# Convolution gates on one core: units one step later, a store moved, SyncE's loop turned elsewhere, a copy ahead of the row sums

## Chip, cores and metric

The kernel runs on 1 core of one Trainium2 chip. The metric is device time in microseconds (us). SyncE (SP) and ScalarE (ACT) issue most DMAs; TensorE (PE), VectorE (DVE), ScalarE and GpSimd (POOL) compute.

## What is computed

The input x is (64, 256, 56, 56) in float32, seen as 8 batches of 8 time frames of 256 channels. It is normalised in groups of 8 channels. Four branches follow, each along another axis (channel, time, row, column): a maximum and a mean along that axis, a 3x3x3 convolution of these two planes, a normalisation over all of the result, and a sigmoid.

```
def _branch(x5, w, g, b, axis):
    y = jnp.moveaxis(x5, axis, 1)
    p = jnp.stack([y.max(axis=1), y.mean(axis=1)], axis=1)
    z = lax.conv_general_dilated(p, w, (1, 1, 1), [(1, 1)] * 3)
    mu = z.mean()
    var = ((z - mu) ** 2).mean()
    z = (z - mu) * lax.rsqrt(var + EPS) * g + b
    return x5 * jnp.moveaxis(jax.nn.sigmoid(z), 1, axis)
...
out = x + 0.25 * (y1 + y2 + y3 + y4)     # branches of the normalised x
```

Since mu and var run over everything, no gate is known before the last convolution: the kernel goes over x twice.

## The kernel before

**Pass 1** goes over 8 batches of 16 steps (STEPS). A tile is one time frame of one half of the channels (128 partitions x 3136 pixels): tiles 0 to 7 are the lower half g = 0, tiles 8 to 15 the upper half g = 1. Four slots hold tiles. In step i:

- SyncE loads tile i+1 (L597) once the slot's tile of four steps ago has been read by all (free_slot, L444 to L449). Then, for step i+1, it issues the input DMAs of the convolution units (units_in, L476 and L483).
- TensorE sums tile i into a strip (L1282), works on tile i-2 (L1291, L1301), takes the group mean (L1314, L1315), runs the first unit of the step (L1257), takes the variance (L1320), and then runs the step's second unit, if there is one.
- ScalarE reads the strip (L868) and the mean (L875), squares (L883), normalises tile i-1 in place (L896), forms the row sums of tile i-2 in pieces (L848), empties the PSUM bank of the step's unit (L807, L808 or L819), and takes the root for tile i (L915). The second unit of a step is emptied early in the next step.
- VectorE works on tile i-2: maximum of its two halves (L1077), running maximum over time (L1081, not for tiles 0 and 8), a further fold (L1090), the reciprocal for tile i-1 (L1096, in front of which it needs ScalarE's root), then reductions (L1099 to L1131). GpSimd sums tile i-2.

For the first tile of each half (t2 = 0) the running maximum is started by ScalarE's copy of the tile into TACC (L910). It is read by L1081 of the tile after it, one step later.

**Units.** Each batch has 20 large units ("2", 16 of them, and "34", 4) and 2 small ones ("1"). A unit needs planes that the batch stored to DRAM: the lower half's in step 10, the upper half's in step 2 of the next batch (L615, L617). So the 8 units of the lower channels stand in steps -3 (that is 13) and on, and the 14 upper ones begin at step SECOND. units_of_entry spreads them evenly:

```
    steps = [FIRST + q * (SECOND - FIRST) // len(low) for q in range(len(low))]
    steps += [SECOND + q * (STEPS + FIRST - SECOND) // len(high) for q in range(len(high))]
```

A "2" unit may load its input only when TensorE is done with the "2" unit two before it, a "34" unit when the "34" before it is done (L469). The small units also read p1_d and s1_d, the channel maxima and channel sums; these are stored by p1_store (1 DMA) and s1_store (7 DMAs, L517).

**Loops.** Every engine runs batch 0 unrolled, a hardware loop (Fori) over batches 1 to 7, and a last part that drains. SyncE's loop turns (L659) behind step 15, in front of the loads of tiles 0 and 1 of the next batch.

**Pass 2** loads x again, builds the gates and writes the result. The change doesn't touch it.

Of the kernel before, what the change touches and what calls it, by code (L numbers as in the profile page):

```python
# [27 lines left out]
STEPS = HALVES * T  # L28
# [4 lines left out]
SLOTS = 4  # L33
# [4 lines left out]
DFROM = AROWS + PROWS  # L38


FIRST, SECOND = -3, 3

# [65 lines left out]
def build(nc, x, w_str, w_sr, w_trh, w_trw, gamma, beta, k_sq, k_mask, k_mask1, k_kind, k_gate, k_sel, out):  # L110
    B = x.shape[0] // T
# [7 lines left out]
    with ctx:  # L119
        def sem(name):  # L120
            return ctx.enter_context(nc.semaphore(name))
# [35 lines left out]
        V = take(SLOTS, HW)  # L157
# [20 lines left out]
        TACC = take(2, HW)  # L178
# [91 lines left out]
        t_maxed = sem("t_maxed")  # L270
# [29 lines left out]
        s1_out = sem("s1_out")  # L300
# [32 lines left out]
        def at(b, i):  # L333

            return b * STEPS + i
# [32 lines left out]
        def q_of(kind, u):  # L368
            return units.index((kind, u))
# [4 lines left out]
        def stat_of(kind, u):  # L374

            return by_dve.index((kind, u))
# [129 lines left out]
        def p1_store(e, queue, up):  # L506

            queue.wait_ge(cb_up, (e + 1) * T)
            queue.dma_start(p1_d[e, 1:T + 1, :].rearrange("t (k i) -> k t i", i=SQ32),
                         CB[0:NSQ].rearrange("p (t i) -> p t i", i=SQ32)).then_inc(up, 16)  # L510

        def s1_store(e, queue, up):

            queue.wait_ge(cs_up, e + 1)
            for ch in range(CHUNKS):
                row = ch % 4 * COLS + ch // 4 * T
                queue.dma_start(s1_d[e, 1:T + 1, ch * CH:(ch + 1) * CH], CS[row:row + T]).then_inc(up, 16)  # L517
# [31 lines left out]
        def _(sp):  # L549
# [20 lines left out]
            def units_in(b, i):  # L570

                for e, q, kind, u in placed(b, i) if i < STEPS else placed(b + 1, 0):
                    unit_in(e, kind, u, sp)

            def step1(b, i, first, last):
                if i + 1 == FIRST % STEPS and not last:


                    if not first:
                        sp.wait_ge(unit_mm, b * NU - sum(k >= i for k in unit_step))  # L580
                    sp.wait_ge(p2_out[0], (b + 1) * 16)
                    sp.wait_ge(p34_out[0], (b + 1) * 16)
                    sp.wait_ge(pads_out, PADS)
                    assert all(units[q][0] == "1" for q in range(NU) if unit_step[q] >= i)
                if i == SECOND and not first:
                    sp.wait_ge(p34_out[1], b * 16)
                if i + 1 == unit_step[q_of("1", 0)] and not first:

                    sp.wait_ge(s1_out, b * 16 * CHUNKS)
                    sp.wait_ge(p1_out, b * 16)  # L590

                for k in () if last else (0, 1) if i == 0 else (i + 1,) if i + 1 < STEPS else ():
                    slot, n = k % SLOTS, at(b, k)
                    if not (first and k < SLOTS):

                        free_slot(sp, n - SLOTS + 1)
                    sp.dma_start(V[:, slot, :], xt[b, k // T, k % T]).then_inc(x_in[slot], 16)  # L597
                if first and i == 0:
                    for dst, src in small:
                        sp.dma_start(dst, src).then_inc(consts_in, 16)  # L600
                if first and i == 2:
                    pads()
                if i + 1 != SECOND:
                    units_in(b, i + 1)

                g = {T + 2: 0, 2: 1}.get(i)
                if (g == 0 and not last) or (g == 1 and not first):
                    e = b if g == 0 else b - 1
                    n = at(e, T * (g + 1))
                    sp.wait_ge(sums_up, n)  # L610
                    sp.wait_ge(maxes_up, n)
                    sp.wait_ge(w_summed, n)
                    sp.wait_ge(t_rows_up, e * HALVES + g + 1)
                    sp.wait_ge(rm_up, n)
                    sp.dma_start(p2_d[e, 1 + P * g:1 + P * (g + 1), :],  # L615
                                 PLN.rearrange("p k n -> p (k n)")).then_inc(p2_out[g], 16)
                    sp.dma_start(p34_d[e, 1 + P * g:1 + P * (g + 1), :],  # L617
                                 P34[:, g]).then_inc(p34_out[g], 16)
                    sp.dma_start(st_d[e, g], RM[:, g].rearrange("p a n -> p (a n)")).then_inc(st_out[g], 16)

                if i == SECOND + 1 and not first:
                    p1_store(b - 1, sp, p1_out)
                if i + 1 == SECOND and not first and not last:
                    s1_store(b - 1, sp, s1_out)
                    sp.wait_ge(pads_out, PADS)
                    sp.wait_ge(p2_out[1], b * 16)
                    sp.wait_ge(p34_out[1], b * 16)
                    units_in(b, SECOND)
# [25 lines left out]
                            sp.wait_ge(unit_out, e * NU + first_high + number + 1)  # L654
                            sp.dma_start(V[:, k, :], xt[0, 0, k]).then_inc(y_in[k], 16)

            for i in range(STEPS):
                step1(0, i, True, False)
            with sp.Fori(1, B) as b:  # L659
                for i in range(STEPS):  # L660
                    step1(b, i, False, False)
            for i in range(SECOND):
                step1(B, i, False, True)
            end()


# [123 lines left out]
        def _(act):  # L790
            def unit(e, q, kind, u):

                act.wait_ge(unit_mm, e * NU + q + 1)
                src = PS[:, CONV + q % 2, :]
                ring = RING[kind]
                outs = {"2": z2_out, "34": z34_out, "1": z1_out}[kind]
                per = COUNT[kind] // ring
                fresh = at_end(e, kind, u) and not (kind == "34" and u == old[kind])
                if fresh:
                    act.wait_ge(p34_out[0], B * 16)  # L800
                    act.wait_ge(p34_out[1], B * 16)
                else:
                    act.wait_ge(outs[u % ring], (e * per + u // ring) * 16)
                dst = unit_output(e, kind, u)
                if kind == "2":
                    src = src[:, 0:CB2 * N2]
                    nc.scalar.activation(dst, src, ACT.Copy, accum_out=S2[:, 0, e, u:u + 1])  # L807
                    nc.scalar.activation(JUNK3[:, q % 2, :], src, ACT.Square,  # L808
                                         accum_out=S2[:, 1, e, u:u + 1]).then_inc(unit_out, 1)
                    return  # L810
                if not fresh:
                    before = stat_of(kind, u - ring) + 1 if u >= ring else 0
                    act.wait_ge(unit_stat, e * NSTAT + before)
                if kind == "34":
                    dst = dst.rearrange("p (k s n) -> p s k n", s=2, n=N34)
                    src = src[:, 0:CB34 * 2 * N34].rearrange("p (s k n) -> p s k n", s=2, n=N34)
                else:
                    dst, src = dst[0:H], src[0:H, 0:T // 2 * W]
                nc.scalar.copy(dst, src).then_inc(unit_out, 1)  # L819
# [3 lines left out]
            def step1(b, i, first, last):  # L823
# [7 lines left out]
                tile_here = lagged(i, 2, first, last)  # L831
                if tile_here:
                    j2, m2 = (i - 2) % STEPS, at(b, i - 2)
                    g2, t2 = j2 // T, j2 % T
                    sums = pooled(g2, 1, t2, 1)

                def rows(lo, hi):

                    if not tile_here:
                        return  # L840
                    if lo == 0:
                        act.wait_ge(v_up, m2 + 1)
                        if not (first and i == 2):
                            act.wait_ge(w_summed, m2)
                        if t2 == 0 and not first:
                            act.wait_ge(p34_out[g2], b * 16)
                    for h in range(lo, hi):
                        ins = nc.scalar.activation(JUNK2[:, h, :], V[:, j2 % SLOTS, h * W:(h + 1) * W], ACT.Copy,  # L848
                                                   accum_out=sums[:, column(h):column(h) + 1])
                    if hi == AROWS:  # L850
                        ins.then_inc(w_summed, 1)
# [7 lines left out]
                rows(0, 2)  # L859
                for e, q, kind, u in late(b, i):  # L860
                    unit(e, q, kind, u)
                rows(2, 5)
                if not last:

# [34 lines left out]
                if tile_here and t2 == T - 1:  # L899
# [4 lines left out]
                            ins = nc.scalar.copy(dims(PLN, PL2 + r * PLANE2 + half * W // 2, (2 * W, 2), (W, 2), (2, ACROSS), (1, 2)),  # L904
                                                 dims(PS[:, TSUM, :], r * W + half * 2, (512, 2), (QO * W, 2), (QO, ACROSS), (1, 2)))
                    ins.then_inc(t_rows_up, 1)
                if tile_here and t2 == 0:
                    if not (first and j2 == 0):
                        act.wait_ge(t_maxed, m2)
                    nc.scalar.copy(TACC[:, 0], V[:, j2 % SLOTS, :]).then_inc(t_maxed, 1)  # L910
                for e, q, kind, u in place(b, i, 0):
                    unit(e, q, kind, u)
                if not last:
# [516 lines left out]
```

## Time and profile before

| what | value |
|---|---|
| median of 3 runs | 3413.65 us (3410.15 to 3418.41) |
| profiled execution | 3431.83 us, its span 3430.0 us |
| pass 1 with its drain | about 2.3 ms of the span |
| busy share of the span | VectorE 89%, TensorE 80%, ScalarE 71%, GpSimd 43% |
| VectorE's time from tile 0 of batch 5 to tile 0 of batch 6 | 264.2 us |

Batches 1 to 7 of pass 1 repeat one pattern, so one batch is read closely and the rest through sums. A time in the trace is counted from the start of the span. Batch 5 begins on VectorE (tile 0) at 1376.7 us.

### The profile page before, as it was taken

The page shows a single profiled execution, that of the slowest core. Times are in us where ns is not written, and L with a number is a line of the kernel's source. Part 1 is how long each engine was busy: PE and PEld are TensorE (multiplying, and loading weights), DVE is VectorE, ACT ScalarE, POOL GpSimd, SP SyncE. Part 2 cuts the span into 40 slices and gives each one's busy share as a digit, 9 for nine tenths or more (in the row PEclk, how much of TensorE's full clock was granted, in tenths as well). Part 3 has the DMA queues.
Part 4 walks back from the last instruction along what each step waited for, and adds up shares of the span by engine and source line. Part 5 has one row for each costly group of instructions (what it writes and reads, how often), then busy time and mean ns, then how long its engine had stood idle before and what let it go on. Part 6 is the DMA issues. An engine that isn't in the chain of part 4 may idle for free.

```text
span 3430.0 us, 46712 instructions
## 1 busy us (share of the span) xinstructions
PE 2748.3 (80%) x12388; PEld 1757.3 (51%) x12388; DVE 3050.3 (89%) x2850; ACT 2451.3 (71%) x6285; POOL 1481.9 (43%) x1297
## 2 busy tenths in 40 slices
PE   6788998999999999899899899557676566665565
PEld 4565776676676676676676676233333222222222
DVE  6999899899899899899899899239998888887888
ACT  4677677676777676786777777138887777776777
POOL 2697676677576676676676676400000000000000
PEclk8889999999999999999999999778888888888888
DMA  3256766675675775776775775688999999999998
GB/s 126 99 192 196 207 224 207 193 237 188 214 232 173 221 245 175 233 223 188 224 235 169 233 225 156 169 284 354 421 417 414 389 379 378 385 387 385 362 385 362
DMA packets 231866, 899.19 MB, mean 262 GB/s; under 512 B 80281, under 2 KB 141885, under 8 KB 176117
## 3 DMA queue, kind: packets, MB, share of 16 engines
q1 hardware_dynamic: 157205, 857.13, 70.0%
q10 hardware_dynamic: 72672, 36.25, 3.9%
q0 software_dynamic: 1712, 2.79, 0.5%
q8 instruction: 91, 1.49, 0.2%
q14 instruction: 186, 1.52, 0.2%
HBM read 575.64 MB, written 320.43 MB: 261 GB/s over the span
## 4 chain that ended last, share of the span: by engine, by line
POOL 30%; issue 23%; DMA 18%; ACT 8%; DVE 7%; PE 2%; SPq 2%; POOLq 1%; ACTq 0%; DVEq 0%
POOL S L743 10%; DMA S<-z_d 9%; DMA out<-S 7%; POOL S L756 6%; POOL S L752 5%; ACT S L950 3%; POOL S L749 3%; POOL S L771 3%; ACT S L925 2%; ACT S L975 2%; POOL S L766 2%; DVE S L1203 2%; PE PS L1363 2%; SPq L476 1%; DVE S L1127 1%
## 5 line engine op out<-in xcount | busy, mean ns | idle before, releaser
L1363 PE MATMUL PS<-S 112*128 112x448 bf16 (+1 forms) x2688 | 686.6, 412 | 409.9 <-DVE S L1203 404.0
L1257 PE MATMUL PS<-S 120*128 120x392 f32 (+3 forms) x2304 | 749.3, 477 | 71.5 <-DMA S<-p_d 70.6
L1282 PE MATMUL PS<-S 128*128 128x224 f32 x3584 | 753.9, 371 | 63.9 <-DMA S<-x 36.6
L1282 PEld LDWEIGHTS PS<-S 128*128 128x128 f32 x3584 | 710.4, 201 | 86.0 <-issue 50.8
L743 POOL TENSOR_TENSOR S<-S 128x2240 f32<-128x2240 f32 x96 | 476.2, 4960 | 502.3 <-DVE S L1090 500.5
L1363 PEld LDWEIGHTS PS<-S 112*128 112x128 bf16 (+1 forms) x2688 | 275.2, 110 | 767.0 <-DVE S L1203 462.9
L1257 PEld LDWEIGHTS PS<-S 120*128 120x128 f32 x2304 | 434.9, 194 | 301.5 <-issue 293.2
L848 ACT ACTIVATE S<-S 128x56 bf16<-128x56 f32 x2048 | 482.4, 238 | 63.0 <-issue 61.8
L1208 DVE SCALAR_TENSOR_TENSOR S<-S 128x3136 f32<-128x3136 f32 x128 | 446.1, 3485 | 44.2 <-ACT S L950 40.0
L1203 DVE TENSOR_TENSOR S<-PS,S 128x1344 f32<-128x1344 f32 (+1 forms) x384 | 454.6, 1237 | 10.4 <-PE PS L1363 10.3
L1099 DVE TENSOR_REDUCE S<-S 128x28 f32<-128x1568 f32 x256 | 442.2, 1767 | 0.0
L1127 DVE TRANSPOSE_TENSOR_REDUCE S<-S 128x98 f32<-128x3136 f32 x128 | 439.1, 3431 | 0.0
L975 ACT ACTIVATE S<-S 128x3136 f32<-128x3136 f32 x128 | 370.7, 2896 | 88.0 <-DVE S L1208 88.0
L848 ACT ACTIVATION_READ_ACCUMULATOR S<-S 128x1 f32 x2048 | 387.1, 189 | 0.1
L950 ACT ACTIVATE S<-S 128x3136 f32<-128x3136 f32 x128 | 382.7, 2990 | 2.2 <-issue 2.2
L896 ACT ACTIVATE S<-S 128x3136 f32<-128x3136 f32 x128 | 382.7, 2990 | 0.0
L883 ACT ACTIVATE S<-S 128x3136 bf16<-128x3136 f32 x128 | 371.4, 2902 | 15.2 <-issue 15.1
L1081 DVE TENSOR_TENSOR S<-S 128x3136 f32<-128x3136 f32 x96 | 329.7, 3434 | 9.5 <-ACT S L910 9.5
L1077 DVE TENSOR_TENSOR S<-S 128x1568 f32<-128x1568 f32 x128 | 231.6, 1810 | 86.8 <-ACT S L896 70.7
L756 POOL TENSOR_TENSOR S<-S 128x392 f32<-128x392 f32 (+2 forms) x384 | 267.1, 695 | 30.1
L925 ACT ACTIVATE S<-S 128x112 f32<-128x112 f32 (+2 forms) x193 | 161.2, 987 | 162.8 <-DMA S<-z_d 162.7
L752 POOL TENSOR_TENSOR S<-S 128x784 f32<-128x784 f32 x128 | 238.0, 1859 | 0.0
(116 smaller groups left out, 2867.0 us busy)
## 6 DMA issues: line engine op xcount, KB each, us to landing
S<-x SPq DMA_DIRECT2D x256, 1568.0 KB, 10.9
out<-S SPq DMA_DIRECT2D x128, 1568.0 KB, 17.6
S<-p_d SPq DMA_DIRECT2D x768, 122.5 KB
p_d<-S SPq DMA_DIRECT2D x16, 3360.0 KB, 10.4
z_d<-S ACTq DMA_DIRECT2D x128, 196.0 KB, 7.5
S<-z_d SPq DMA_DIRECT2D x16, 1568.0 KB, 22.8
S<-p_d SPq DMA_DIRECT2D x174, 140.0 KB
p_d<-S SPq DMA_DIRECT2D x16, 1344.0 KB, 14.0
```

What stands on the lines that cost most here:

```text
L743: nc.gpsimd.tensor_tensor(TACC[:, 1, TROWS * W:HW], TACC[:, 1, TROWS * W:HW], v[:, TROWS * W:HW], ALU.add).then_inc(t_summed, 1)
L756: nc.gpsimd.tensor_tensor(WT[:, :, 0:left], WT[:, :, 0:left], WT[:, :, left:2 * left], ALU.add).then_inc(w_tree, 1)
L848: ins = nc.scalar.activation(JUNK2[:, h, :], V[:, j2 % SLOTS, h * W:(h + 1) * W], ACT.Copy, accum_out=sums[:, column(h):column(h) + 1])
L950: nc.scalar.activation(v, v, ACT.Identity, scale=R4[:, g8, t8:t8 + 1], bias=NM4[:, g8, t8:t8 + 1]).then_inc(xm_up, 1)
L975: nc.scalar.activation(v, v, ACT.Identity, scale=1.0, bias=PM[:, g9, t9:t9 + 1]).then_inc(done, 1)
L1099: nc.vector.tensor_reduce(half_of(pooled(g, 0, t, 1), e), dims(v, 2 * e * W, (QO * W, DOWN), (W, 2), (1, W)), AX.X, ALU.max)
L1127: nc.vector.tensor_reduce(cx, v.rearrange("p (k i) -> p k i", i=SQ32), AX.X, ALU.max, apply_transpose=True).then_inc(maxed, 1)
L1203: nc.vector.tensor_tensor(AB[:, cols].rearrange("p (n c) -> p n c", c=CH), PS[:, bank:bank + nb, 0:CH], G2F[g][:, cols].rearrange("p (n c) ...
L1208: nc.vector.scalar_tensor_tensor(out=v, in0=AB, scalar=IR4[:, g, t:t + 1], in1=v, op0=ALU.add, op1=ALU.mult).then_inc(scaled, 1)
L1257: last = nc.tensor.matmul(dst, band_[:, tap, :], src, start=(number == 0), stop=(number == TAPS - 1), skip_group_check=True)
L1282: ins = nc.tensor.matmul(PS[:, HSUM, 0:HB], IDN, V[:, i % SLOTS, ch * HB:(ch + 1) * HB], start=(ch == 0), stop=(ch == HW // HB - 1))
L1363: ins = nc.tensor.matmul(dst, GT[0:k, j % 2, s, :], SELR[0:k, j % ROWS, cols], start=(s == 0), stop=(s == 2))
```

## The change

SECOND goes from 3 to 4. s1_store, which stood behind the store of the upper planes in step 2, stands in step 6 (SECOND + 2). p1_store moves from step 4 to step 5, since it goes with SECOND. SyncE's step is split into tile_in (the tile's load) and behind_tile (all else), and its loop now turns between the two in step 14, behind the load of tile 15. ScalarE's copy into TACC moves from the end of its step to between the first two row sums and the next three.

```
-FIRST, SECOND = -3, 3
+FIRST, SECOND = -3, 4
...
                 if i == SECOND + 1 and not first:
                     p1_store(b - 1, sp, p1_out)
+                if i == SECOND + 2 and not first:
+                    s1_store(b - 1, sp, s1_out)
                 if i + 1 == SECOND and not first and not last:
-                    s1_store(b - 1, sp, s1_out)
                     sp.wait_ge(pads_out, PADS)
...
-            for i in range(STEPS):
-                step1(0, i, True, False)
+            turn = STEPS - 2
+            for i in range(turn + 1):
+                tile_in(0, i, True, False)
+                if i < turn:
+                    behind_tile(0, i, True, False)
             with sp.Fori(1, B) as b:
-                for i in range(STEPS):
-                    step1(b, i, False, False)
+                for i in range(turn, STEPS):
+                    if i > turn:
+                        tile_in(b - 1, i, False, False)
+                    behind_tile(b - 1, i, False, False)
+                for i in range(turn + 1):
+                    tile_in(b, i, False, False)
+                    if i < turn:
+                        behind_tile(b, i, False, False)
...
                 rows(0, 2)
                 for e, q, kind, u in late(b, i):
                     unit(e, q, kind, u)
+                if tile_here and t2 == 0:
+                    if not (first and j2 == 0):
+                        act.wait_ge(t_maxed, m2)
+                    nc.scalar.copy(TACC[:, 0], V[:, j2 % SLOTS, :]).then_inc(t_maxed, 1)
                 rows(2, 5)
...
-                if tile_here and t2 == 0:
-                    if not (first and j2 == 0):
-                        act.wait_ge(t_maxed, m2)
-                    nc.scalar.copy(TACC[:, 0], V[:, j2 % SLOTS, :]).then_inc(t_maxed, 1)
```

By the formula above, the steps that hold two units were 13, 0, 3, 5, 8 and 10, and are now 13, 4, 5, 7, 9 and 11. All other steps hold one. Step 5 held "34" then "2" and now holds "2" then "34". Step 11 now holds a "34" and a small unit.

SyncE, in the loop, steps 2 and 3 before: behind the state of the upper half (st_d) come the seven DMAs of the channel sums (s_d), and then the waits for the stored planes in front of the first upper unit's input (S<-p_d).

```order
84 L619 ISA
85 L619 DMA st_d<-S 128x24
86 L517 ISA [waits cs_up]
87 L517 DMA s_d<-S 8x448
```

```order
98 L517 ISA
99 L517 DMA s_d<-S 8x448
100 L469 REGISTER_ALU [waits p34_out1,p2_out1,pads_out]
101 L476 ISA [waits unit_mm]
102 L476 DMA S<-p_d 20x2x784
```

The same place after:

```order
117 L621 ISA
118 L621 DMA st_d<-S 128x24
119 L444 ISA
120 L597 ISA [waits t_maxed,w_summed,maxed,t_mm,t_summed,w_tree]
121 L597 DMA S<-x 128x3136
122 L469 REGISTER_ALU [waits p34_out1,p2_out1,pads_out]
123 L476 ISA [waits unit_mm]
124 L476 DMA S<-p_d 20x2x784
```

The load of tile 4 (L597) now goes ahead of the wait for the planes, and the channel sums are gone from here. They come back in step 6, behind the inputs of the two units of step 7 and ahead of the load of tile 8 (after):

```order
223 L476 ISA
224 L476 DMA S<-p_d 20x2x784
225 L517 DMA s_d<-S 8x448 [waits cs_up]
226 L517 ISA
```

```order
237 L517 DMA s_d<-S 8x448
238 L444 ISA
239 L597 ISA [waits t_maxed,w_summed,maxed,t_mm,t_summed,w_tree]
240 L597 DMA S<-x 128x3136
241 L469 REGISTER_ALU
242 L483 ISA [waits unit_mm]
243 L483 DMA S<-p_d 20x8x224
```

ScalarE, step 2 of the loop, before: the copy (L910, 128x3136) is behind the normalising activation (L896).

```order
259 L848 ACTIVATE S<-S 128x56
260 L883 ACTIVATE S<-S 128x3136
261 L848 ACTIVATE S<-S 128x56 x2
262 L890 ACTIVATE S<-S 128x1
263 L848 ACTIVATE S<-S 128x56 x2
264 L896 ACTIVATE S<-S 128x3136
265 L848 ACTIVATE S<-S 128x56 x4
266 L910 COPY S<-S 128x3136
```

After, the copy (L882) is in front of the read of the strip (L889, which was L868):

```order
247 L497 DMA z_d<-S 128x2x196
248 L865 ACTIVATE S<-S 128x56 x2
249 L882 COPY S<-S 128x3136
250 L865 ACTIVATE S<-S 128x56 x3
251 L886 REGISTER_ALU
252 L889 ACTIVATE S<-PS 128x224
```

The same copy stands the same way in step 10, for tile 8.

## Rows read from the trace of the kernel before

**Rows 1.** The page: busy time; the loads of x, KB and median us to landing.

```profile
PE 2748.3 (80%) x12388; PEld 1757.3 (51%) x12388; DVE 3050.3 (89%) x2850; ACT 2451.3 (71%) x6285; POOL 1481.9 (43%) x1297
...
S<-x SPq DMA_DIRECT2D x256, 1568.0 KB, 10.9
```

**Rows 2.** Waits of VectorE, whole span: us in total, times, longest us.

```profile
DVE S L1061 <- DMA S<-k_sel: 84.6, 1, 84.6
DVE S L1077 <- ACT S L896: 70.7, 12, 10.1
...
DVE S L1077 <- issue: 10.3, 6, 2.5
...
DVE S L1081 <- ACT S L910: 9.5, 6, 1.8
```

**Rows 3.** Waits of VectorE, 280 to 340 us, then 340 to 2100 us.

```profile
DVE S L1077 <- ACT S L896: 5.6, 3, 2.2
...
DVE S L1077 <- ACT S L896: 59.6, 8, 10.1
```

**Rows 4.** Windows: batch 5; two stretches of it. Busy us by engine, clock, DMA.

```profile
1376.70:1640.90 264.20, 247.75 (x1164) 174.45 (x1164) 252.20 (x247) 195.18 (x732) 182.95 (x158) 0.97 0.69 212
...
1403.30:1409.40 6.10, 6.10 (x15) 3.37 (x15) 6.00 (x5) 2.27 (x9) 5.40 (x8) 0.71 1.03 235
1409.40:1480.00 70.60, 70.60 (x337) 49.97 (x338) 62.73 (x54) 50.77 (x202) 45.96 (x36) 1.00 0.70 200
```

**Rows 5.** Timeline of VectorE, tiles 1 to 4 of batch 5.

```profile
1389.58 1.79 DVE L1077 TENSOR_TENSOR S<-S 128x1568 f32<-128x1568 f32 x1
1393.20 3.42 DVE L1081 TENSOR_TENSOR S<-S 128x3136 f32<-128x3136 f32 x1 [1.83 <-ACT S L910]
...
1430.64 1.79 DVE L1077 TENSOR_TENSOR S<-S 128x1568 f32<-128x1568 f32 x1 [7.55 <-ACT S L896]
1446.45 1.79 DVE L1077 TENSOR_TENSOR S<-S 128x1568 f32<-128x1568 f32 x1
```

**Rows 6.** Timeline of TensorE, steps 3 to 7 of batch 5.

```profile
1403.30 6.10 PE L1257 MATMUL PS<-S 120*128 120x392 f32 x12 [5.99 <-DMA S<-p_d]
1409.37 4.47 PE L1257 MATMUL PS<-S 120*128 120x392 f32 x12
...
1427.12 5.54 PE L1282 MATMUL PS<-S 128*128 128x224 f32 x28
...
1445.36 5.46 PE L1282 MATMUL PS<-S 128*128 128x224 f32 x28
...
1458.81 5.54 PE L1282 MATMUL PS<-S 128*128 128x224 f32 x28
```

**Rows 7.** Timeline of SyncE's DMA issues, steps 2 and 3 of batch 5.

```profile
1383.66 8.64 SPq L517 DMA_DIRECT2D s_d<-S  x7
1396.16 5.59 SPq L476 DMA_DIRECT2D S<-p_d  x12
1402.22 0.36 SPq L597 DMA_DIRECT2D S<-x  x1
```

**Rows 8.** Timeline of ScalarE, batch 5: the copy, and two normalising activations.

```profile
1390.37 2.80 ACT L910 COPY S<-S 128x3136 f32<-128x3136 f32 x1
...
1427.62 2.98 ACT L896 ACTIVATE S<-S 128x3136 f32<-128x3136 f32 x1
...
1459.31 2.99 ACT L896 ACTIVATE S<-S 128x3136 f32<-128x3136 f32 x1
```

**Rows 9.** Timelines at the turn of the loops: SyncE, then TensorE.

```profile
1308.49 0.36 SPq L597 DMA_DIRECT2D S<-x  x1
...
1317.97 3.11 SPq L476 DMA_DIRECT2D S<-p_d  x6
1328.12 0.36 SPq L597 DMA_DIRECT2D S<-x  x1
...
1336.43 1.11 PE L1282 MATMUL PS<-S 128*128 128x224 f32 x2 [5.09 <-issue]
```

More of the change, by code:

```diff
@@ L573, in units_in, with tile_in @@
                     unit_in(e, kind, u, sp)
-            def step1(b, i, first, last):
+            def tile_in(b, i, first, last):
                 if i + 1 == FIRST % STEPS and not last:
@@ L597, in step1, with behind_tile @@
                     sp.dma_start(V[:, slot, :], xt[b, k // T, k % T]).then_inc(x_in[slot], 16)
+            def behind_tile(b, i, first, last):
                 if first and i == 0:
@@ L655, in end @@
                             sp.dma_start(V[:, k, :], xt[0, 0, k]).then_inc(y_in[k], 16)
-            for i in range(STEPS):
-                step1(0, i, True, False)
-            with sp.Fori(1, B) as b:
-                for i in range(STEPS):
-                    step1(b, i, False, False)
+            turn = STEPS - 2
[3 more added lines that the diff above has]
+                    behind_tile(0, i, True, False)
+            with sp.Fori(1, B) as b:
+                for i in range(turn, STEPS):
[6 more added lines that the diff above has]
+                        behind_tile(b, i, False, False)
+            for i in range(turn, STEPS):
+                if i > turn:
+                    tile_in(B - 1, i, False, False)
+                behind_tile(B - 1, i, False, False)
             for i in range(SECOND):
-                step1(B, i, False, True)
+                tile_in(B, i, False, True)
+                behind_tile(B, i, False, True)
             end()
```

## The prediction

> **What bounds the kernel now.** I read the page first, for where the time goes: VectorE is busy 89% of the span, TensorE, second, 80% [rows 1]. Then the windows, for one batch: batch 5 takes 264.2 us, and VectorE is busy in 252.2 of them, TensorE in 247.8, ScalarE in 195.2 [rows 4]. So VectorE bounds pass 1, TensorE is only 4.4 us behind it, and what can be won is VectorE's idle time. The view of waits says what that is. Over the span, VectorE waits 70.7 us in 12 times for ScalarE's normalised tile (L1077 behind L896), 9.5 us in 6 times for ScalarE's copy (L1081 behind L910), and 10.3 us in 6 times at its own loop turn, which is put down to issue [rows 2]. The largest single wait, 84.6 us for k_sel, lies in the drain between the passes [rows 2].
>
> The timelines show why. At tile 3 of batch 5 VectorE idles 7.55 us [rows 5]; of the 70.7 us, 59.6 us lie between 340 and 2100 us in 8 waits, up to 10.1 us long [rows 3]; one in each of batches 1 to 7 is that at tile 3, and these seven make 59.3 us. Followed back: the normalising of tile 3 starts only at 1427.62 and ends at 1430.60, when VectorE resumes [rows 5, 8]. In step 3 TensorE sat idle 5.99 us in front of the first upper unit, for its input [rows 6]. That input was issued at 1396.16, behind the seven DMAs of the channel sums, 8.64 us [rows 7], and the wait for the planes to land. The load of tile 4 stands behind it as well, at 1402.22 [rows 7]. Everything in step 3 that comes behind the unit (variance, root, and step 4's strip, mean and normalising) is late by this wait.
>
> **The change, part by part.** *Units from step 4.* The planes are stored in step 2 as before, but needed a step later. Step 3 keeps one unit, a lower one whose planes have been out since step 10 of the batch before. Without the idle 5.99 us its unit starts at 1403.30 - 5.99 = 1397.3; at 4.47 us, as the unit behind it took [rows 6], and 0.1 us for the variance (my estimate), step 4 begins at 1401.9. The planes land by about 1396 (that is when the input could be issued), the twelve input DMAs take 5.6 us [rows 7], so they are out at 1402. The last of them were out at 1401.7 before, and TensorE's two units ran from 1403.30 without a second stop [rows 6, 7], so an input lands within 2 to 5 us. TensorE wants it in step 4 only behind strip, sums and mean, some 9 us into the step (13.45 us of a step with one unit, less the unit's 4.47 [rows 6]), at 1411. The input is early by 4 us or more, and the wait goes.
>
> Where does it go? TensorE's steps cost 18.2 us with two units (1427.12 to 1445.36) and 13.45 with one (1445.36 to 1458.81) [rows 6]; 6 of 16 steps have two, before and after, which makes 244 us in a batch, against VectorE's 252.2. But they now bunch: steps 4, 5, 7 and 9. From the start of a strip to the end of normalising the tile before it are 16.9 us (1445.36 to 1459.31 + 2.99) [rows 6, 8]. VectorE needs 15.8 us a tile (1430.64 to 1446.45) [rows 5]. So VectorE gets to tile 3 at 1389.58 + 2 x 15.8 = 1421.2, and it is ready at 1401.9 + 16.9 = 1418.8: slack 2.4 us. From there to tile 9 TensorE needs 4 x 18.2 + 2 x 13.45 = 99.7 us. VectorE needs 6 x 15.8 = 94.8, less 3.4 because tile 8 has no running maximum (L1081, 3.42 us, [rows 5]), plus some 2.4 for statistics and the eight small maxima of tile 7 (my estimate from the spacing of its tiles): 93.8. TensorE loses 5.9 us against it, so a wait of 3.5 us would be left at tile 9. Against this stands that step 0 has one unit less, so TensorE is 4.5 us earlier there. How much of that reaches step 3 depends on the waits for slots and on ScalarE: bounds 0 and 4.5 us, giving a wait of 3.5 or none. I take some 3 us as carried, since in steps 1 to 3 neither engine waits for a tile's load in this trace for long, and a left wait of 0.5 us.
>
> *Sums stored in step 6.* Their seven DMAs now stand behind the input of the second unit of step 7, which waits for the unit of step 6, and ahead of tile 8's load. By the same timing step 6 begins at 1435 to 1438, its unit ends 13.5 us later, the six input DMAs take 3 us, and the sums 8.64 us at the old price [rows 7]. The load of tile 8 would go out at about 1460 to 1463 and land some 11 us later at the page's median [rows 1], less where it is quick, at 1467 to 1474; TensorE begins step 8 at 1467 to 1470. The old price was paid right behind the store of the planes on the same queue, so it may be less here; the other DMAs of this queue cost 0.47 us each (5.59 us for 12, [rows 7]), which makes 3.3 us, and then nothing is late. Bounds 0 and 5 us a batch; I take 1.0, nearer to the cheap row, because no large store precedes it now. p1_store is one DMA and costs nothing, hidden in SyncE's wait for a slot.
>
> *SyncE's turn.* Before, the last input DMAs of step 15 end at 1321.1 and tile 0's load goes out at 1328.1 [rows 9]: some 6.6 us of turn. It isn't shortened, only moved behind tile 15's load (1308.49). The inputs of step 15 then start near 1315.4, are out at 1318.2 and landed by 1323. TensorE can't begin step 15 before tile 15 has landed, some 7 to 11 us behind 1308.49, and wants the unit 9 us later, at 1325 or after. That is early by 2 us or more, and this cover is what the edit spends; without it each us late would be one of TensorE's, not yet of VectorE's. Tile 0's load gets some 2 to 3 us earlier. TensorE's first strip, though, started at 1336.43 after 5.09 us of issue [rows 9], its own turn, which stays. I cost this at nothing; at most it returns 3 us in a batch, which would be slack.
>
> *The copy.* It takes 2.80 us at 1390.37 and ends 0.03 us in front of L1081 [rows 5, 8]. Ahead of the row sums it is done some 14 us sooner, so the 9.5 us [rows 2] go. It delays the strip's read, mean, squares and normalising of that step by up to 2.80 us, against VectorE's slack at tile 1; there step 0's missing unit pays. In step 10 ScalarE begins earlier relative to TensorE, for step 9 has two units now. Bounds 0 and 2.8 us twice a batch; I take 0.
>
> **A rule weighed.** After its 5.99 us of idle TensorE was granted 0.71 for the next 6.1 us, between its two levels of 1.2 and 2.4 GHz, and then 1.00; the unit took 6.10 us, not 4.47 [rows 4, 6]. By this row, no idle stretch, no slow unit, as my sum has it. The Trainium skill, "TensorE: Matmul & The Clock Gate", Part 1, says the same with the other sign: half rate is the default state and activity releases it, so the shorter waits for VectorE that steps 1 to 3 now have, with one unit each, could bring it back. One such slow unit is 1.63 us in a batch by the row, 11 us in all, and the time would be 3361 by that rule.
>
> **The sum.** Removed: 59.3 us at tile 3 of seven batches, 9.5 us for the copy [rows 2], and 3.4 us of the 5.6 us that VectorE waits around the start of batch 1 [rows 3], together 72.2 us. The 2.2 us left of that wait are for tile 15 of batch 0, and the rest of the 70.7 us are for the first tile of all; both stay. Left or new: 7 x (0.5 + 1.0) = 10.5 us. Net 61.7 us. The drain and pass 2 keep their order. The profiled execution took 3431.83 us, 18 above the median of the runs; the saving is in waits that repeat in every batch, so I take it off the median: 3413.65 - 61.7 = 3352. The profiled execution should then read about 3370.
>
> **The rivals.** *Forecast*: the waits go, up to 4 us a batch come back: 3341 to 3369. Chance 0.60.
>
> *The wait comes back at tiles 5 to 9*, from bunched units and the late load of tile 8 together: 3.5 + 5 us a batch at the worst bounds, 4 to 8 taken: 3370 to 3397. For it: TensorE has but 4.4 us less to do than VectorE [rows 4]. Chance 0.21.
>
> *The same stall a step later*: the upper input is late in step 4 as it was in step 3. It would take 9 us more than the rows show; the time would be within 7 us of 3413.65. Chance 0.04.
>
> *Slower*: SyncE, which issues in order, sits in front of the second input of step 7 until TensorE's unit of step 6 is done, and tile 8's load waits behind it and the seven stores. Its own delay moves step 8, the next slots and the next loads. It decides from 72.2 / 7 = 10.3 us a batch, that is if stores and wait hold the load some 12 us beyond my times. Stores at twice their old price do that: 8.6 us on top of 5, less 2, makes 9 to 12 us, and 3413 to 3425. Against it: nothing large is on the queue then. Chance 0.08.
>
> *More than summed*: also VectorE's 10.3 us of issue shrink [rows 2] and nothing comes back: 3331 to 3341. Chance 0.07.
>
> **The numbers.** This kernel's measurement tells some 0.2% (7 us) from no change. Faster by more: 0.60 + 0.21 + 0.07 = 0.88; within: 0.04; slower: 0.08. The range, 3336 to 3388, takes in the forecast, two thirds of the returning wait and half of the larger gain. The predicted time is 3352.
>
> **What would show it.** Right: the wait at tile 3 is gone in every batch, VectorE's wait for the copy near zero, a batch takes 253 to 256 us, TensorE doesn't idle for S<-p_d in the loop, and the sums take well under 8.64 us. Wrong: a new wait of VectorE behind L896's successor at tiles 5, 7 or 9; TensorE idle for S<-x in step 8; or for S<-p_d in step 15 behind SyncE's turn.

## The result and the profile after

The changed kernel takes 3397.47 us (median of 12 runs, 3387.41 to 3405.05), the kernel before 3417.12 us over its 12 runs. The ratio is 0.9936, 95% interval 0.9923 to 0.9948: faster by 0.6%, some 22 us, where 62 were forecast. The time lies above the range of 3336 to 3388. The profiled execution took 3396.0 us, 36 less than the one before. Of these, 24.6 us lie in pass 1 (from VectorE's tile 0 of batch 0 to tile 15 of batch 7: 2104.8 us before, 2080.2 after). Most of the rest, 12.4 us, lies behind that tile (1279.2 us before, 1266.8 after); in the other kernels below, whose pass 2 is the same, this part took 1262 to 1278 us. So pass 1 is what is to be explained.

In the changed file the lines have moved: L1077 is now L1094, L1081 is L1098, L896 is L917, L868 is L889, L1282 is L1299, L1257 is L1274, and the copy L910 is L882. L597 is still the load of a tile.

VectorE's waits, whole span:

```profile
DVE S L1078 <- DMA S<-k_sel: 82.9, 1, 82.9
...
DVE S L1094 <- ACT S L917: 62.2, 29, 5.7
...
DVE S L1094 <- issue: 8.9, 6, 1.7
```

The same from 340 to 2100 us:

```profile
DVE S L1094 <- ACT S L917: 56.5, 28, 3.0
```

There is no row for the copy any more: the 9.5 us of [rows 2] are gone. The wait for the normalised tile, though, was 59.6 us in 8 times [rows 3] and is 56.5 us in 28. One long wait in each of seven batches, at tile 3, became four short ones: at tile 3 (15.9 us in all), tile 4 (18.6), tile 5 (12.0) and tile 9 (10.0). Here they are in batch 5, on VectorE's timeline:

```profile
1406.27 1.79 DVE L1094 TENSOR_TENSOR S<-S 128x1568 f32<-128x1568 f32 x1 [0.55 <-ACT S L917]
...
1424.66 1.79 DVE L1094 TENSOR_TENSOR S<-S 128x1568 f32<-128x1568 f32 x1 [2.67 <-ACT S L917]
...
1442.64 1.79 DVE L1094 TENSOR_TENSOR S<-S 128x1568 f32<-128x1568 f32 x1 [1.69 <-ACT S L917]
...
1505.60 1.79 DVE L1094 TENSOR_TENSOR S<-S 128x1568 f32<-128x1568 f32 x1 [1.41 <-ACT S L917]
```

Batch 5 is the mildest at tile 3; the others wait up to 3.0 us there. The windows (batch 5, batch 4, then TensorE's first 8.5 us of step 4 of batch 5 and the 43.3 us behind them) show that VectorE's own work is as before [rows 4]:

```profile
1361.20:1621.70 260.50, 246.87 (x1165) 174.83 (x1164) 252.12 (x248) 194.32 (x730) 172.56 (x158) 0.98 0.69 215
1098.50:1361.20 262.70, 248.04 (x1165) 175.79 (x1164) 251.96 (x247) 194.37 (x730) 172.44 (x158) 0.97 0.69 213
1388.20:1396.70 8.50, 8.47 (x42) 6.81 (x42) 8.40 (x8) 0.91 (x6) 3.87 (x7) 0.82 0.96 247
1396.70:1440.00 43.30, 43.30 (x194) 29.97 (x192) 40.08 (x36) 29.29 (x108) 27.77 (x24) 1.00 0.68 186
```

What holds step 4 back is on TensorE's timeline, from the end of step 3 to the start of step 7 of batch 5:

```profile
1380.75 0.28 PE L1337 MATMUL PS<-S 128*128 128x1 f32 x2
1388.22 7.01 PE L1299 MATMUL PS<-S 128*128 128x224 f32 x28 [7.19 <-DMA S<-x]
...
1398.77 4.47 PE L1274 MATMUL PS<-S 120*128 120x392 f32 x12
1403.08 0.28 PE L1337 MATMUL PS<-S 128*128 128x1 f32 x2
1403.22 4.47 PE L1274 MATMUL PS<-S 120*128 120x392 f32 x12
1407.52 5.46 PE L1299 MATMUL PS<-S 128*128 128x224 f32 x28
...
1425.68 5.46 PE L1299 MATMUL PS<-S 128*128 128x224 f32 x28
...
1439.12 1.19 PE L1299 MATMUL PS<-S 128*128 128x224 f32 x5
```

The 5.99 us of idle for the unit's input [rows 6] are gone. In their place stand 7.19 us for the tile. TensorE's waits from 340 to 2100 us, before and then after, say the same of the other batches:

```profile
PE PS L1257 <- DMA S<-p_d: 46.5, 8, 9.1
...
PE PS L1299 <- DMA S<-x: 53.9, 15, 8.8
```

In front of step 4 the idle time is 6.3 to 8.8 us in the seven batches, 7.85 on the mean. SyncE's issues and the DMA view of the same stretch (us to landing) say why:

```profile
1365.45 0.38 SPq L617 DMA_DIRECT2D p_d<-S  x1
1366.01 0.37 SPq L619 DMA_DIRECT2D p_d<-S  x1
...
1372.67 0.35 SPq L597 DMA_DIRECT2D S<-x  x1
1383.15 5.58 SPq L476 DMA_DIRECT2D S<-p_d  x12
...
1442.04 3.10 SPq L517 DMA_DIRECT2D s_d<-S  x7
```

```profile
p_d<-S SPq DMA_DIRECT2D x1, 3360.0 KB, 13.8
S<-x SPq DMA_DIRECT2D x1, 1568.0 KB, 15.5
```

Tile 4's load used to be issued at 1402.22 [rows 7], 25.5 us behind VectorE's tile 0 and behind the wait for the stored planes, so that these had always landed first; it landed 10.7 us later. Now it is issued as soon as its slot is free, 11.5 us behind tile 0 and 7.2 us behind the issue of 4.7 MB of stores, and lands 15.5 us later, at 1388.2 (15.2 to 17.1 us later in the seven batches). TensorE had been ready since 1381.0.

### The profile page after: what moved, and what is told of

Same layout as the page of the kernel before. It is cut to its first block, busy times and chain, and to the rows that moved or that the text cites. A ratio compares the mean times of both kernels' runs of the same rounds, so it can differ in the third digit from the quotient of the medians.

```text
span 3394.2 us, 46712 instructions
## 1 busy us (share of the span) xinstructions
PE 2742.0 (81%) x12388; PEld 1759.8 (52%) x12388; DVE 3049.0 (90%) x2850; ACT 2448.2 (72%) x6285; POOL 1431.4 (42%) x1297
## 4 chain that ended last, share of the span: by engine, by line
DVE 28%; PE 26%; DMA 21%; issue 13%; ACT 10%; ACTq 1%; SPq 1%; POOL 0%; DVEq 0%; POOLq 0%
PE PS L1274 10%; DMA S<-z_d 9%; PE PS L1299 9%; DVE S L1144 7%; DMA out<-S 7%; DVE S L1116 6%; ACT S L967 3%; DMA S<-x 3%; DVE S L1148 3%; ACT S L942 3%; PE PS L1318 2%; ACT S L992 2%; PE PS L1308 2%; DVE S L1220 2%; DVE S L1127 2%
## 5 line engine op out<-in xcount | busy, mean ns | idle before, releaser
L1299 PE MATMUL PS<-S 128*128 128x224 f32 x3584 | 763.9, 374 | 104.1 <-DMA S<-x 69.7
L1299 PEld LDWEIGHTS PS<-S 128*128 128x128 f32 x3584 | 716.8, 203 | 129.4 <-DMA S<-x 74.2
L1274 PE MATMUL PS<-S 120*128 120x392 f32 (+3 forms) x2304 | 733.1, 470 | 22.0 <-DMA S<-p_d 20.0
L1274 PEld LDWEIGHTS PS<-S 120*128 120x128 f32 x2304 | 427.6, 191 | 242.7 <-issue 235.9
L1225 DVE SCALAR_TENSOR_TENSOR S<-S 128x3136 f32<-128x3136 f32 x128 | 446.0, 3485 | 44.5 <-ACT S L967 40.2
L1220 DVE TENSOR_TENSOR S<-PS,S 128x1344 f32<-128x1344 f32 (+1 forms) x384 | 454.9, 1238 | 12.4 <-PE PS L1380 12.2
L917 ACT ACTIVATE S<-S 128x3136 f32<-128x3136 f32 x128 | 382.6, 2989 | 0.0
L1098 DVE TENSOR_TENSOR S<-S 128x3136 f32<-128x3136 f32 x96 | 329.6, 3433 | 0.0
L1094 DVE TENSOR_TENSOR S<-S 128x1568 f32<-128x1568 f32 x128 | 231.5, 1809 | 75.6 <-ACT S L917 62.2
## 6 DMA issues: line engine op xcount, KB each, us to landing
S<-p_d SPq DMA_DIRECT2D x768, 122.5 KB
S<-z_d SPq DMA_DIRECT2D x16, 1568.0 KB, 22.4
```

Of the source, the lines that this page charges most:

```text
L917: nc.scalar.activation(v, v, ACT.Identity, scale=RM[:, j1 // T, 2, j1 % T:j1 % T + 1], bias=NMR[:, j1 % 2:j1 % 2 + 1]).then_inc(v_up, 1)
L1220: nc.vector.tensor_tensor(AB[:, cols].rearrange("p (n c) -> p n c", c=CH), PS[:, bank:bank + nb, 0:CH], G2F[g][:, cols].rearrange("p (n c) ...
L1225: nc.vector.scalar_tensor_tensor(out=v, in0=AB, scalar=IR4[:, g, t:t + 1], in1=v, op0=ALU.add, op1=ALU.mult).then_inc(scaled, 1)
L1274: last = nc.tensor.matmul(dst, band_[:, tap, :], src, start=(number == 0), stop=(number == TAPS - 1), skip_group_check=True)
L1299: ins = nc.tensor.matmul(PS[:, HSUM, 0:HB], IDN, V[:, i % SLOTS, ch * HB:(ch + 1) * HB], start=(ch == 0), stop=(ch == HW // HB - 1))
```

## The experiments

Two theories of the 56.5 us. **A**: the late load of tile 4 takes the slack, and the bunched steps then show as waits. **B**: the bunched steps alone do it. All ratios are to the kernel before (1.0), with 95% intervals; the changed kernel has 0.9936. The edits are against the changed kernel except where said.

**1. Both plane stores behind the load.** The upper half's stores go out in step 3.

```
-                g = {T + 2: 0, 2: 1}.get(i)
+                g = {T + 2: 0, 3: 1}.get(i)
```

> The changed kernel, but the planes of the upper half are stored in step 3, behind the load of tile 4, not in step 2 ahead of it. Theory A (the load of tile 4, issued 6 us behind two large stores, lands only 15.5 us later and holds step 4 of TensorE back by 7.2 us; the loss at tiles 3 to 5 starts there): the load lands in 7 to 9 us, TensorE's idle time for x in step 4 goes, its input for the first upper unit now comes 0 to 5 us late instead, and 30 to 50 us of VectorE's waits behind the normalising go: 3350 to 3370 us, ratio to the kernel before 0.980 to 0.987. Theory B (the bunched double steps 4, 5, 7 and 9 alone cause the waits, as the prediction had it): less than 10 us change, ratio 0.991 to 0.994.

Measured: 3411.19 us, ratio 0.9977 (0.9962 to 0.9992), slower than the changed kernel, against both theories' numbers. The load did land 7.9 us after its issue in batch 5, TensorE didn't wait for it, and the wait at tile 3 was gone; but the planes were late instead. TensorE's timeline, step 4:

```profile
1384.04 5.54 PE L1299 MATMUL PS<-S 128*128 128x224 f32 x28
...
1402.02 6.73 PE L1274 MATMUL PS<-S 120*128 120x392 f32 x12 [8.76 <-DMA S<-p_d]
```

VectorE waited 42.5 us at tile 4 over the seven batches, not 18.6. A's mechanism (the landing) shows; its price was wrong, since I let the input be 0 to 5 us late and it was nearly 9. Planes and tile both want the queues in the same 10 us.

**2. Upper units spread evenly.**

```
+    steps = [-3, -2, -2, -1, 0, 1, 2, 3] + [4, 4, 5, 6, 6, 7, 8, 8, 9, 10, 10, 11, 12, 12]
```

> The changed kernel with the upper units spread by hand, so that two units stand in steps 4, 6, 8, 10 and 12 (here the two small ones) and 14, and never in two steps in a row. Theory A (late load starts it): the wait at tile 3 stays (2 to 3 us a batch), that at tile 4 stays in part because step 4 still begins without slack, that at tile 5 goes: 10 to 20 us faster than the changed kernel, ratio 0.988 to 0.991. Theory B (bunching is all): all waits of tiles 3 to 9 go, 50 us or more faster than the changed kernel, ratio 0.979 or less.

Measured: 3406.47 us, ratio 0.9976 (0.9955 to 0.9997). It is slower than the changed kernel, and neither number was met. The waits at tiles 3 (15.9) and 4 (18.7) stayed, as A has it, and that at tile 5 went; B, which wanted all of them gone, falls. The wait at tile 9 stayed too (9.4), and a new one of 16.0 us came at tile 10. TensorE's timeline in step 10:

```profile
1500.90 0.38 PE L1333 MATMUL PS<-S 128*128 128x1 f32 x2 [2.70 <-ACT S L891]
```

There it waits for ScalarE's read of the strip. On ScalarE the copy ran from 1497.02 to 1499.81 and the read at 1500.43, with no idle time between; TensorE had been ready since 1498.2. So the copy, which now stands in front of the read, accounts for this wait by the timeline; no run takes it out with these steps.

**3. The copy back at the end of the step.**

```
                 for e, q, kind, u in late(b, i):
                     unit(e, q, kind, u)
-                if tile_here and t2 == 0:
-                    if not (first and j2 == 0):
-                        act.wait_ge(t_maxed, m2)
-                    nc.scalar.copy(TACC[:, 0], V[:, j2 % SLOTS, :]).then_inc(t_maxed, 1)
                 rows(2, 5)
...
                     ins.then_inc(t_rows_up, 1)
+                if tile_here and t2 == 0:
+                    if not (first and j2 == 0):
+                        act.wait_ge(t_maxed, m2)
+                    nc.scalar.copy(TACC[:, 0], V[:, j2 % SLOTS, :]).then_inc(t_maxed, 1)
```

> The changed kernel with ScalarE's copy back at the end of its step. If the copy's new place pays as summed (9.5 us): VectorE waits for it again, 1 to 2 us at tile 9, where TensorE and ScalarE now are the late ones, and perhaps nothing at tile 1: 3 to 13 us slower than the changed kernel, ratio 0.994 to 0.998. The rival is that the copy ahead of the strip's read delays the normalising and so costs as much as it gives: no change, or up to 5 us faster.

Measured: 3411.18 us, ratio 0.9975 (0.9957 to 0.9993): the first of the two expectations, the copy's new place pays. VectorE's waits, 340 to 2100 us:

```profile
DVE S L1094 <- ACT S L913: 49.4, 28, 2.7
DVE S L1098 <- ACT S L927: 12.8, 7, 1.8
```

The copy's wait is at tile 9, once a batch. The other wait is 7 us shorter than in the changed kernel, all at tile 3 (8.8, not 15.9). This isn't shown to be what the copy in front costs: here tile 4's load went out 1.2 us later and landed 14.3 us after its issue on the mean, not 16.3, so that TensorE waited 1.5 us a batch less for it. Number 4, with the copy in front, has 8.9 us at tile 3; number 8, with the copy at the end, has 13.5.

**4. SyncE's turn behind step 15 again.** Both halves of a step in one loop over STEPS, as before.

> The changed kernel with SyncE's loop turning behind step 15 again. If the turn's place is worth nothing, as predicted: tile 0's load goes out 3 to 5 us later, TensorE starts step 0 some 3 us later, VectorE's slack of 4 to 7 us at tiles 15 to 1 takes it up, and the time is within 5 us of the changed kernel, ratio 0.992 to 0.995. If those 3 us reach step 3: 15 to 25 us slower, ratio 0.998 to 1.001.

Measured: 3397.40 us, ratio 0.9941 (0.9923 to 0.9959): worth nothing, as predicted. VectorE's waits for the normalising are 48.1 us here, against 56.5, at the same time: 8 us of them between two kernels tell nothing by themselves.

**5. The small plane store behind the load.** The large store stays in step 2; p34_d and the state go out in step 3, and the first upper units, which read p2_d alone, wait for that alone.

```
+            def rest_store(e, g):
+                sp.dma_start(p34_d[e, 1 + P * g:1 + P * (g + 1), :],
+                             P34[:, g]).then_inc(p34_out[g], 16)
+                sp.dma_start(st_d[e, g], RM[:, g].rearrange("p a n -> p (a n)")).then_inc(st_out[g], 16)
...
+                    if g == 0:
+                        rest_store(e, g)
+                if i == 3 and not first:
+                    rest_store(b - 1, 1)
...
                     sp.wait_ge(p2_out[1], b * 16)
-                    sp.wait_ge(p34_out[1], b * 16)
                     units_in(b, SECOND)
```

> The changed kernel, but of the upper half's two plane stores only the large one (3.4 MB) stays in step 2; the small one (1.3 MB) and the state go out in step 3 behind the load of tile 4, and the first upper units wait for the large one alone. Theory A (the late load of tile 4 starts the loss): the load lands some 3 to 5 us sooner, without delaying the input as storing both later did; TensorE's wait of 7 us shrinks to 2 to 4, the wait at tile 3 goes (16 us in all) and that at tile 4 shrinks: 15 to 30 us faster than the changed kernel, ratio 0.985 to 0.990. Theory B (only the bunched steps): within 5 us of the changed kernel, ratio 0.992 to 0.995. Rival C: the load lands as late as before, since it now shares with both: no change.

Measured: 3364.91 us, ratio 0.9844 (0.9819 to 0.9869), some 31 us faster than the changed kernel, just beyond A's number. In batch 5 the load landed 11.0 us after its issue, and 11.5 on the mean of seven, against 16.3. TensorE's timeline there, and VectorE's waits from 340 to 2080 us:

```profile
1361.83 7.25 PE L1304 MATMUL PS<-S 128*128 128x224 f32 x28 [2.64 <-DMA S<-x]
```

```profile
DVE S L1099 <- ACT S L922: 15.5, 15, 1.7
DVE S L1099 <- issue: 10.6, 6, 2.1
```

The units are as bunched as in the changed kernel, yet of 56.5 us of waits 15.5 are left: none at tile 3, 0.5 at tile 4, 5.6 at tile 5, 9.1 at tile 9, 0.4 at tile 11. A batch takes 256 to 258 us. TensorE still idles 2.2 to 3.9 us for the tile in front of step 4. The edit also lets the first upper input go out 3.3 us sooner behind tile 0, but TensorE waits for no such input in either kernel. This decides for A.

**6. A further copy in front of the load.** 1.6 MB from x to an unused place in DRAM, in step 3; its result is used by nothing.

```
+                if i == 3 and not last:
+                    if not first:
+                        sp.wait_ge(extra_out, b * 16)
+                    sp.dma_start(e_d[:, :], xt[0, 0, 0]).then_inc(extra_out, 16)
```

> The changed kernel with one more DMA, a copy of 1.6 MB from x to an unused place in DRAM, issued by SyncE in step 3 right ahead of the load of tile 4; everything else as changed. Theory A (traffic in front of this load is on the path): the load lands 3 to 8 us later, TensorE waits as much longer for it, and each batch is longer by nearly that: 20 to 55 us slower than the changed kernel, ratio 1.000 to 1.010. Theory B (the load's landing doesn't matter, TensorE's work in steps 4 and 5 does): within 7 us of the changed kernel.

Measured: 3427.31 us, ratio 1.0014 (1.0001 to 1.0028), 27 us slower than the changed kernel by the ratios. The DMA view has the load of tile 4 landing 21.6 us after its issue; then TensorE's timeline and VectorE's waits from 340 to 2100 us:

```profile
S<-x SPq DMA_DIRECT2D x1, 1568.0 KB, 21.6
```

```profile
1408.85 8.39 PE L1305 MATMUL PS<-S 128*128 128x224 f32 x28 [13.31 <-DMA S<-x]
```

```profile
DVE S L1100 <- ACT S L923: 90.2, 29, 8.6
```

In batch 5, 6.1 us more to landing make 6.1 us more of idle on TensorE. On the mean of the seven batches the landing takes 4.6 us longer (20.9, not 16.3), TensorE idles 4.5 us longer, and VectorE's wait at tile 3 grows by 4.6 us a batch, from 15.9 to 48.1 us in all; those at tiles 4, 5 and 9 stay at 18.7, 11.9 and 9.8. So the load's landing is on the path one for one, and the later waits are what the bunched steps cost once no slack is left.

**7. The sums back in step 2.**

```
+                if i == 2 and not first and not last:
+                    s1_store(b - 1, sp, s1_out)
...
-                if i == SECOND + 2 and not first:
-                    s1_store(b - 1, sp, s1_out)
```

> The changed kernel with the channel sums stored in step 2 again, behind the planes. The seven DMAs should cost 8 to 9 us of SyncE's time there, and the load of tile 4 goes out at 4 us later than in the changed kernel (it waited for its slot some 4 us anyway), in traffic as dense: it lands 0 to 4 us later, each batch is longer by up to that, 0 to 28 us slower, ratio 0.994 to 1.002. If instead the load's landing is set by the stores alone: no change, ratio 0.992 to 0.995.

Measured: 3405.71 us, ratio 0.9961 (0.9937 to 0.9985). SyncE's issues, step 2 and 3 of batch 5:

```profile
1369.59 3.46 SPq L517 DMA_DIRECT2D s_d<-S  x7
1373.89 0.38 SPq L597 DMA_DIRECT2D S<-x  x1
```

Seven DMAs took 3.46 us, behind the very stores behind which they took 8.64 before [rows 7]. In all batches they took 3.1 to 3.5 us. The load went out no later behind tile 0 than in the changed kernel (11.4 us, by its slot), landed 17.2 us after its issue on the mean, not 16.3, and the wait at tile 3 was 20.1 us, not 15.9. The move of the sums is worth a few microseconds at best; the intervals overlap.

**8. The units' step and the sums alone.** The changed kernel with turn and copy as before.

> The kernel before with SECOND = 4 and the sums in step 6 alone: SyncE's turn and ScalarE's copy as before. The waits at tiles 3, 4, 5 and 9 come as in the changed kernel (8 us a batch), and the copy's wait at tile 9 (some 1.8 us a batch, as measured with the copy put back) comes on top; the turn is worth nothing. 10 to 17 us slower than the changed kernel, ratio 0.997 to 0.999. If the turn and the copy carried the gain together, the ratio is 1.000 or more.

Measured: 3411.44 us, ratio 0.9976 (0.9963 to 0.9989), as expected. Of the 0.64% that the changed kernel gained, some 0.2% is the units' step with the sums, and about 0.4%, some 13 us, the copy, as in number 3. In the kernel before, VectorE waited 9.5 us for the copy [rows 2]; with the units moved and the copy at the end it waits 12.8 us, here and in number 3. No run moves the copy alone.

The last four start from number 5.

**9. The second unit of step 9 moved to step 10.**

```
+    steps[len(low):] = [4, 4, 5, 5, 6, 7, 7, 8, 9, 10, 10, 11, 11, 12]
```

> The kernel with the small plane store behind tile 4's load (the last one, ratio 0.984), and the second unit of step 9 moved to step 10, so that two units stand in steps 4, 5, 7, 10, 11 and 13. What is left there of new waits is 9.1 us in 7 waits at tile 9, which step 9's second unit causes by the prediction's own reckoning. Theory A (that reckoning holds once the load is in time): the wait at tile 9 goes, TensorE's slack at tile 11 just holds: 3 to 9 us faster than without the shift, ratio 0.9815 to 0.9838. Rival: steps 10 and 11 in a row bring the wait back at tile 10 or 11: no change.

Measured: 3373.83 us, ratio 0.9863 (0.983 to 0.9896): no gain. The 9.1 us at tile 9 went, and 15.1 us came at tile 10 and 4.9 at tile 11. It is the wait of number 2 again, in step 10 of batch 5:

```profile
1474.61 0.38 PE L1337 MATMUL PS<-S 128*128 128x1 f32 x2 [2.26 <-ACT S L895]
1474.85 0.36 PE L1338 MATMUL PS<-S 128*128 128x1 f32 x2
1475.07 6.00 PE L1280 MATMUL PS<-S 120*128 120x392 f32 x12
```

**10. With the turn behind step 15.**

> The kernel with the small plane store behind tile 4's load, and SyncE's loop turning behind step 15 again. With the late load gone as the bound, this shows whether the turn's place was only hidden by it. If it is worth nothing, as predicted: ratio 0.983 to 0.986. If TensorE's 3 us at step 0 count now: 7 to 20 us slower, ratio 0.986 to 0.990.

Measured: 3359.98 us, ratio 0.9822 (0.9792 to 0.9851), the lowest time of all, and not apart from number 5, since the intervals overlap. The turn is worth nothing here either.

**11. With the copy at the end.**

> The kernel with the small plane store behind tile 4's load, and ScalarE's copy back at the end of its step. With the copy put back in the changed kernel VectorE waited 12.8 us for it at tile 9 and 7 us less for the normalising at tile 3. Here there is no wait at tile 3 to give back: 10 to 20 us slower than with the copy in front, ratio 0.987 to 0.990. If the copy in front costs as much as it gives: ratio 0.983 to 0.986.

Measured: 3380.74 us, ratio 0.9890 (0.9859 to 0.992), some 16 us slower than number 5 (the intervals just touch) and clearly slower than number 10: VectorE waits 12.8 us for the copy in 7 times, and 17.7 us, not 15.5, for the normalising. The copy's place pays.

**12. With the shift, and the lower half's small store behind the load of tile 12.**

```
+                if i == T + 3 and not last:
+                    rest_store(b, 0)
```

> As the one with the shift, and the lower half's small plane store goes behind the load of tile 12 as well (step 11 instead of 10). That load lands 13.7 us after its issue and TensorE waits 0.7 us for it in batch 5, but VectorE has 2 to 4 us in hand there. If loads count only where the slack is gone: within 4 us of the kernel with the shift. If tile 12's load matters too: up to 7 us faster.

Measured: 3371.94 us, ratio 0.9860 (0.983 to 0.989), as number 9. The load of tile 12 landed in 11.3 us in place of 15.6 in batch 5 and nothing came of it. It tells less than was meant: the 0.7 us for which TensorE waited for tile 12 stood in number 5, and in number 9, with steps 10 and 11 heavier, TensorE doesn't wait for that tile in any batch, so there was nothing to gain.

## Why the prediction was wrong

*What bounds the kernel, and what the old wait was:* right. VectorE's idle time in pass 1 fell by about what a batch got shorter, and all three old waits named as removable (tile 3 behind the unit's input, the copy, the start of batch 1) are gone in their old form: 72.2 us, as summed.

*Where the wait goes:* this step failed. It has TensorE begin step 4 at 1401.9, 25.2 us behind VectorE's tile 0, by its own work and the unit's input, or up to 4.5 us sooner. It costs the planes' landing and the input's, but gives the load of tile 4 no landing time, though it had just said that this load stood behind the same wait. Freed from it, the load runs beside the stores. Measured in batch 5: TensorE is done with step 3 at 19.8 us behind tile 0, sooner than forecast, then idles 7.19 us and starts at 27.0. In number 5, where only the large store goes out ahead of the load, it starts at 22.4. VectorE came to tile 3 at 44.5 us, to the tenth as forecast; the 2.4 us of slack there, 5.4 with the 3 us carried, were used up by the load.

*The size of what is left:* the term 7 x (0.5 + 1.0) = 10.5 us was 56.5. By number 5 some 41 us of these come from the late load; with it landing 4.9 us a batch sooner 15.5 us are left, close to the term, and of these a part may still be the load's, since TensorE idles for it there too. The ratio of number 5 would turn 3413.65 into some 3360, inside the range. The reckoning of TensorE's work held: it took 100.4 us from step 4 to step 10 (99.7 forecast), and the wait it put at tile 9 is there, 1.4 us a batch. What it missed, since it looked at the end of the stretch alone, are tiles 4 and 5, where two double steps in a row (18.4 and 18.0 us a tile against 15.8) have nothing to draw on once the slack is gone.

*The sums in step 6:* the 1.0 us a batch was 0. Seven DMAs took 3.10 us, the load of tile 8 landed 7.9 us after its issue, and TensorE did not wait. That a large store in front makes them dear is not so (number 7).

*SyncE's turn:* cost at nothing and was nothing, twice (numbers 4 and 10). *The copy:* its 9.5 us went. That its delay of the strip's read costs nothing held in the changed kernel as far as the runs tell: number 3 doesn't show a cost in step 2, and number 11 shows none. In step 10, with one unit in step 9, TensorE waits over 2 us for that read (numbers 2 and 9).

*The rule weighed:* the sum had no idle stretch left and so no slow work behind one. TensorE's strip behind the new idle time took 7.01 us instead of 5.46, the granted clock was 0.82 over the first 8.5 us, and it was 1.00 later; in the seven batches these strips took 7.0 to 8.3 us, 17 us in all above 5.46. So behind the idle stretch the clock was down, and the late load costs this as well. In steps 1 to 3, where I weighed that idle stretches might do it, they did not: the strips there took 5.54 to 5.57 us. The Trainium skill, "TensorE: Matmul & The Clock Gate", Part 1, says that half rate is what an idle array gets. The trace agrees, with 0.82 behind the idle stretch. The time named for this rule, 3361, should have been 3363 (3352 and 11.4).

*The rivals:* the one that came nearest was the second, the wait come back at tiles 5 to 9; its time was 3370 to 3397. That its price fits is in part luck: its places began two tiles sooner, and its cause was to be the load of tile 8, for which nothing waited. The third rival had the right step and the wrong transfer.

*Open:* why the seven DMAs of the sums took 8.6 to 9.3 us in batches 2 to 7 of the kernel before and 3.1 to 3.8 in all others; the 12 us by which the two profiled executions differ behind pass 1; and what would be left with tile 4's load in time in full, since no run has that without late planes.

## What to carry to other kernels

When a wait is taken out of an in-order queue, follow every transfer that stood behind it, not only the one it was for: each now starts earlier, beside other traffic, and needs a landing time read from a row with that traffic. Then look whether something large in front of it is needed less soon; splitting the store by who reads it first gave more than the whole change. Slack in an evenly loaded pipeline is a sum over steps, and is to be followed tile by tile, not only to the end of the stretch: a loss at its start that uses up the slack lets each heavy step behind it show in full.

## What the runs showed of the hardware

The load of one tile (1568 KB), from issue to landing, over batches 1 to 7: 6.6 to 7.8 us for tiles 3 and 8 in the kernel before, and 9.6 to 10.8 us for its tile 4, right behind twelve input DMAs of 122.5 KB. With the 3.4 MB store issued some 7 us ahead, and 1.3 MB behind the load, it took 11.0 to 12.2 us (number 5), with 4.7 MB ahead 15.2 to 17.1 (the changed kernel), and with a copy of 1.6 MB more 19.8 to 22.2 (number 6). Its own issue took 0.35 to 0.36 us each time: nothing on SyncE shows the difference.

An idle stretch of TensorE of 6.3 to 8.8 us was followed by a strip of 7.0 to 8.3 us instead of 5.46 (the changed kernel). Behind 2.2 to 3.9 us of idle it took 7.0 to 8.5 us in six batches and 5.56 in one (number 5).
